# Scores of the 16-head cross attentions contracted over 64 rows, two row halves into two banks

## The diff under test

In the layers with two parts per unit, the score matmul of part k takes only rows 64k to 64k+63 of the queries and the keys, and so one row half of TensorE's array. For layer 10 the four heads of a part already lie in those rows. For layer 4 the heads are dealt out anew: each unit gets four heads from either row half, which permutes the heads in `kheads1`, in the columns of the value weights and their bias, and in the rows of the output weights (one block of `out_t`, now computed in four pieces of 32 columns, each written to its own 32 partitions). The key product on GpSimd is made in two halves, and GpSimd copies the value bias into the new order.

```diff
--- before.py
+++ after.py
@@ -89,6 +89,11 @@
         + ["l3a_bq", "l3a_bk", "l3x_fmb", "l3x_sign", "eps", "tiny", "unround"])
 VEC = {n: i for i, n in enumerate(VECS)}
 assert len(VECS) <= 128
+
+
+def by_slot(columns):
+
+    return columns.rearrange("p (k b c) -> p b k c", k=2, b=2)
 
 
 def heads_of(chunk, heads=HALF):
@@ -419,12 +424,18 @@
 
 
         value_bias2 = sb("value_bias2", [M, P])
+        value_bias1 = sb("value_bias1", [P, P])
         OUT_GROUPS = ((3, range(0, 2)), (5, range(2, 6)), (4, range(6, 10)), (2, range(10, OUT_BLOCKS)))
 
         def out_pe(pe, n):
             loaded(pe, "out_t")
             b, blocks = OUT_GROUPS[n]
             for i, blk in enumerate(blocks):
+                if blk == OUT_AT["l1x_o"]:
+                    for r, c in enumerate((0, 2, 1, 3)):
+                        mm = nc.tensor.matmul(bank[b][32 * r:32 * r + 32, P * i:P * i + P],
+                                              w("out_t", P * blk + 32 * c, P * blk + 32 * c + 32), centre, start=True, stop=True)
+                    continue
                 mm = nc.tensor.matmul(bank[b][:, P * i:P * i + P], w("out_t", P * blk, P * blk + P), centre, start=True, stop=True)
             if n == 0:
                 nc.tensor.matmul(bank[b][0:M, 2 * P:3 * P], vec("l2x_vb").broadcast_to([P, M]), centre, start=True, stop=True)
@@ -536,7 +547,7 @@
             pe.wait_ge(sig("ctx_vals_kept"), 1)
             for j in range(CHUNKS):
                 rows = rows_of(j)
-                nc.tensor.matmul(bank[j // 4][0:rows, P * (j % 4):P * (j % 4) + P], ctx_rep[:, P * j:P * j + rows], w("l1x_v"),
+                nc.tensor.matmul(bank[j // 4][0:rows, P * (j % 4):P * (j % 4) + P], ctx_rep[:, P * j:P * j + rows], by_slot(w("l1x_v")),
                                  start=True, stop=True)
             nc.tensor.matmul(bank[1][0:M, 2 * P:3 * P], ctx_sb, centred_w("l2x_v"), start=True, stop=True).then_inc(sig("ctx_products"), 1)
 
@@ -589,7 +600,7 @@
             ins.then_inc(sig("ctx_vals_kept"), 1)
 
         def ctx_late_dve(dve):
-            loaded(dve, "l1x_vb")
+            dve.wait_ge(sig("ctx_ones"), 1)
             dve.wait_ge(sig("ctx_products"), 4)
             dve.wait_ge(sig("ctx_zeroed"), 2)
             for n in range(2):
@@ -599,7 +610,7 @@
                         vals1[0:rows, n, js, :, 0:8],
                         bank[k][0:rows, 0:P * nj].rearrange("p (j g) -> p j g", j=nj)[:, :, 64 * n:64 * n + 64]
                         .rearrange("p j (h d) -> p j h d", d=8),
-                        w("l1x_vb")[0:rows, 64 * n:64 * n + 64].rearrange("p (h d) -> p h d", d=8).unsqueeze(1)
+                        value_bias1[0:rows, 64 * n:64 * n + 64].rearrange("p (h d) -> p h d", d=8).unsqueeze(1)
                         .broadcast_to([rows, nj, HALF, 8]), ALU.add).then_inc(sig("ctx_vals1_biased"), 1)
             nc.vector.tensor_tensor(vals2[:, 0:P], bank[1][0:M, 2 * P:3 * P], value_bias2[:, :], ALU.add).then_inc(sig("ctx_vals2_kept"), 1)
 
@@ -607,6 +618,8 @@
 
             nc.gpsimd.memset(vals1[:, :, :, :, :].rearrange("p n j h d -> p (n j h d)"), 0.0).then_inc(sig("ctx_zeroed"), 1)
             nc.gpsimd.memset(vals3[:, :, :, :, :].rearrange("p n j h d -> p (n j h d)"), 0.0).then_inc(sig("ctx_zeroed"), 1)
+            loaded(pool, "l1x_vb")
+            nc.gpsimd.tensor_copy(value_bias1[:, :].rearrange("p (b k c) -> p b k c", b=2, k=2), by_slot(w("l1x_vb"))).then_inc(sig("ctx_ones"), 1)
             nc.gpsimd.memset(vals2[:, P:P + 1], 1.0).then_inc(sig("ctx_ones"), 1)
             loaded(pool, "packmask")
             nc.gpsimd.tensor_copy(ident16[:, :], ident).then_inc(sig("consts"), 1)
@@ -615,8 +628,11 @@
 
         def ctx_late_pool(pool):
             pool.wait_ge(sig("ctx_kept"), 3)
-            nc.gpsimd.tensor_tensor(kheads1[:, :, :], keys1[:, :].unsqueeze(1).broadcast_to([P, 16, M]),
-                                    w("hm8").unsqueeze(2).broadcast_to([P, 16, M]), ALU.mult).then_inc(sig("kheads1"), 1)
+            for half in range(2):
+                heads = w("hm8").rearrange("p (k b h) -> p b k h", k=2, b=2)[:, half]
+                nc.gpsimd.tensor_tensor(kheads1[:, 8 * half:8 * half + 8, :].rearrange("p (k h) m -> p k h m", k=2),
+                                        keys1[:, :].unsqueeze(1).unsqueeze(1).broadcast_to([P, 2, 4, M]),
+                                        heads.unsqueeze(3).broadcast_to([P, 2, 4, M]), ALU.mult).then_inc(sig("kheads1"), 1)
             pool.wait_ge(sig("ctx_kept"), 2)
             for n in range(2):
                 nc.gpsimd.tensor_tensor(kheads3[:, 8 * n:8 * n + 8, :], by_rep(feats3[:, n, :]),
@@ -709,9 +725,11 @@
                         v = a.parts * u + k
                         if v >= len(a.score_banks):
                             a.wait(pe, "less_max", v - len(a.score_banks) + 1)
+
+                        rows = slice(64 * k, 64 * k + 64) if a.parts == 2 else slice(0, P)
                         for blk, h0, nh in a.blocks(half, k):
                             at = M * (h0 % PART)
-                            mm = nc.tensor.matmul(a.scores(v)[:, at:at + M * nh], qT[:, blk, P * t:P * t + P], a.kheads[:, h0:h0 + nh, :],
+                            mm = nc.tensor.matmul(a.scores(v)[:, at:at + M * nh], qT[rows, blk, P * t:P * t + P], a.kheads[rows, h0:h0 + nh, :],
                                                   start=True, stop=True)
                         mm.then_inc(sig("cross_scores"), 1)
                 if beside:
@@ -848,7 +866,7 @@
                     norm_dve(dve, st, a.layer, centred_b(a.bias), st.acc)
 
         l0x = Cross("l0x", 1, 8, PART, 64, kheads0, vals0, 4, 4, NT, (0, 1), (5, 6), [("kheads0", 1)],
-                    [("ctx_vals_kept", 1), ("ctx_ones", 3)],
+                    [("ctx_vals_kept", 1), ("ctx_ones", 4)],
                     "l0x_bout")
 
         def pre_pe(pe, layer):
@@ -1497,7 +1515,7 @@
         def l1a_pool(pool):
             l1f_weights_pool(pool)
 
-        l1x = Cross("l1x", 4, 16, HALF, 8, kheads1, vals1, 1, 1, NT, (0, 1, 2), (3, 6), [("kheads1", 1)], [("vals1", 4)], "l1x_bo")
+        l1x = Cross("l1x", 4, 16, HALF, 8, kheads1, vals1, 1, 1, NT, (0, 1, 2), (3, 6), [("kheads1", 2)], [("vals1", 4)], "l1x_bo")
 
         def l1x_pe(pe):
             loaded(pe, "l1x_q")
```

## The program it belongs to

```python
HEADS, D_K = 16, 8
q_ = (q @ Wq.T + bq).reshape(B, Sq, HEADS, D_K).transpose(0, 2, 1, 3)
k_ = (k @ Wk.T + bk).reshape(B, Sk, HEADS, D_K).transpose(0, 2, 1, 3)
v_ = (v @ Wv.T + bv).reshape(B, Sk, HEADS, D_K).transpose(0, 2, 1, 3)
scores = jnp.einsum('bhqd,bhkd->bhqk', q_, k_) / jnp.sqrt(jnp.float32(D_K))
attn = jax.nn.softmax(scores, axis=-1)
ctx = jnp.einsum('bhqk,bhkd->bhqd', attn, v_)
concat = ctx.transpose(0, 2, 1, 3).reshape(B, Sq, D)
return concat @ Wo.T + bo
```

## The kernel as it stood

| | |
|---|---|
| time, median of 3 runs | 346.07 us (346.0 to 346.83) |
| span of the profiled execution, slowest core | 343.2 us (cores 340.5 to 343.2) |
| TensorE matmul busy | 307.3 us, 90% |
| VectorE busy | 185.1 us, 54% |
| ScalarE busy | 169.2 us, 49% |
| GpSimd busy | 65.0 us, 19% |
| score matmuls, L714, all three cross attentions | 72 records, 19.1 us busy, mean 383 ns |
| chain that ended last, by engine | PE 51%, issue 23%, DVE 12% |
| mean granted clock of cores | 0.985 to 1.000 |

### One profiled run, no edit

How to read it: one execution, slowest core, us unless ns; L and a number is a source line. 1 busy time by engine, 2 the same in 40 slices (tenths; PEclk the granted TensorE clock), 3 DMA queues, 4 the chain that set the end, 5 groups by cost and what they waited for, 6 DMA issues and landing times.

```text
span 343.2 us, 5274 instructions; the slowest of 8 cores (340.5 to 343.2 us)
## 1 busy us (share of the span) xinstructions
PE 307.3 (90%) x1957; PEld 195.0 (57%) x1957; DVE 185.1 (54%) x394; ACT 169.2 (49%) x347; POOL 65.0 (19%) x85
## 2 busy tenths in 40 slices
PE   6898799999988799899998899988897897899887
PEld 2477688455453345564665668734454457546685
DVE  0744573575674767767685197249332118624452
ACT  1555543556434757666675455536742552233412
POOL 1552298006699000000000000000000017000000
PEclk9999999999999989999999999999999999899999
DMA  7995000000000000000000370000000000000000
GB/s 160 310 323 208 1 3 1 0 2 0 0 0 1 2 0 3 0 2 2 2 1 3 97 292 2 2 0 1 2 0 0 0 2 0 3 0 2 0 2 8
DMA packets 2329, 12.31 MB, mean 36 GB/s; under 512 B 512, under 2 KB 640, under 8 KB 1920
## 3 DMA queue, kind: packets, MB, share of 16 engines
q1 hardware_dynamic: 2304, 11.98, 11.0%
HBM read 11.91 MB, written 0.07 MB: 35 GB/s over the span
## 4 chain that ended last, share of the span: by engine, by line
PE 51%; issue 23%; DVE 12%; ACT 5%; POOL 4%; DMA 3%; SPq 1%; POOLq 0%; DVEq 0%; ACTq 0%
PE psum L778 5%; PE psum L1348 5%; PE psum L1329 3%; PE psum L1228 3%; PE psum L714 3%; PE psum L983 3%; PE psum L1409 3%; POOL big L1105 3%; DMA w_sb<-in_weights 3%; PE psum L727 2%; PE psum L221 2%; PE psum L1332 2%; PE psum L233 2%; PE psum L2067 2%; POOL big L1118 2%
## 5 line engine op out<-in xcount | busy, mean ns | idle before, releaser
L221 PE MATMUL psum<-ident 128*128 128x512 bf16 x192 | 51.0, 382 | 0.0
L1470 DVE TENSOR_REDUCE negmax<-psum 128x1 f32<-128x384 f32 (+3 forms) x48 | 28.6, 597 | 12.5 <-PE psum L1332 12.3
L983 PE MATMUL psum<-x_pad,w_sb 128*128 128x512 f32 x64 | 29.3, 598 | 0.5 <-DVE big L1055 0.5
L1437 ACT ACTIVATE expd<-psum,negmax 128x384 f32<-128x384 f32 (+3 forms) x41 | 21.1, 540 | 14.7 <-DVE negmax L1470 14.5
L221 PEld LDWEIGHTS psum<-ident 128*128 128x128 bf16 x192 | 18.6, 99 | 15.8 <-issue 1.1
L1775 POOL MEMSET big<- 128x4 f32 x1 | 0.1, 104 | 114.2 <-DVE x_pad L282 114.2
L778 PE MATMUL psum<-vals,probT 128*128 128x27 f32 (+7 forms) x148 | 20.5, 276 | 0.0
L824 DVE TENSOR_REDUCE smax<-psum 128x4 f32<-128x308 f32 x28 | 13.2, 472 | 12.4 <-PE psum L714 12.4
L778 PEld LDWEIGHTS psum<-vals,probT 128*128 128x128 f32 (+1 forms) x148 | 18.4, 191 | 2.1 <-issue 2.0
L714 PE MATMUL psum<-kheads,qT 128*128 128x308 f32 (+1 forms) x72 | 19.1, 383 | 0.3
L1105 POOL TENSOR_TENSOR big<-big 128x512 f32<-128x512 f32 x10 | 14.4, 1456 | 24.8 <-DVE big L1082 24.8
(11 more groups left out here) (383 smaller groups left out, 648.8 us busy)
## 6 DMA issues: line engine op xcount, KB each, us to landing
w_sb<-in_weights SPq DMA_DIRECT2D x1, 3264.0 KB, 11.6
w_sb<-in_weights SPq DMA_DIRECT2D x1, 2048.0 KB, 18.2
w_sb<-in_weights SPq DMA_DIRECT2D x1, 1104.0 KB, 21.5
w_sb<-in_weights SPq DMA_DIRECT2D x1, 896.0 KB, 9.5
w_sb<-in_weights SPq DMA_DIRECT2D x1, 832.0 KB, 23.0
w_sb<-in_weights SPq DMA_DIRECT2D x1, 720.0 KB, 24.0
w_sb<-in_weights SPq DMA_DIRECT2D x1, 704.0 KB, 11.4
ints_sb<-in_ints SPq DMA_DIRECT2D x1, 512.0 KB, 11.8
```

Source lines behind the costliest of these rows:

```text
L221: nc.tensor.matmul(bank[b].rearrange("p (n c) -> p n c", n=4), ident16[:, :], ident16[:, :].unsqueeze(1).broadcast_to([P, 4, P]), start=Tr ...
L983: nc.tensor.matmul(bank[n], w("l0f_w1", 512 * e + P * blk, 512 * e + P * blk + P), x_all, start=True, stop=True)\
L1437: ins = nc.scalar.activation(l1a_exp[u % 3][:, keys * n:keys * n + keys], bank[u % 3][:, keys * n:keys * n + keys], ACT.Exp, bias=negmax[u ...
L1470: nc.vector.tensor_reduce(negmax[u % 3][:, 0:nh], bank[u % 3][:, 0:nh * keys].rearrange("p (h k) -> p h k", h=nh), X, ALU.max, negate=True ...
```

## A guess before measuring

The prediction took TensorE's scores to pace layer 4's last four units, with VectorE waiting. Its terms, 1.4 - 0.2 - 0.1 - 0.15, gave about 1.0 us less: 345.1 us, range 343.9 to 346.6.

## On the chip

The kernel now needs 5.4% more time.

The changed kernel took 364.8 us (median of 4 runs, 363.74 to 366.23), against 346.45 us for the kernel before in the same runs: a ratio of 1.0542, with a 95% interval of 1.0489 to 1.0595. It is 5% slower.

What follows compares the result with a forecast made beforehand.

Steps and rivals of the forecast that it cites:

- scores set the pace of layer 4's later units: Layer 4's score loop: TensorE paces the last four of eight units, scores holding it 1.12 us while VectorE idles 0.81.
- two record times: Layer 4, each unit: if row tiles run side by side, scores need 0.56 us instead of 1.12.
- The switch: Each unit goes from the full array to the 64-row form and back, an estimated 0.1 us per change.
- The saving: Layer 4, last four units: 0.56 - 0.2 = 0.36 us saved per unit, within VectorE's slack of 0.81.
- The prediction's sum for the layer: Layer 4: 4 x 0.36 = 1.4 us saved, less about 0.2 for changes of array form in the filling.
- The permuted output weights: Ahead of layer 1: eight small records in place of two, costing perhaps 0.15 us.
- the switch in layer 10: Layer 10, two units: no gain, as the fourth score matmul waits for VectorE, and 0.1 us lost.
- the expected gain: Whole kernel: 1.4 - 0.2 - 0.1 - 0.15, about 1.0 us less.
- Its rival for a slower time: Halves don't overlap; ten units at 0.2 us plus 0.15 make about 347.8 us; slower by over 0.3%: 0.13.

## Review

### Why the prediction was wrong

The main cause: in layer 4 the 64-row score matmuls bring TensorE's granted clock down from 2.4 to 1.2 GHz on some cores of every execution. It falls while the pipeline fills, around 200 us, and stays down until the layer ends near 241 us (on two of the three cores that fell in the profiled execution, and by their spans on 2 to 7 of 8 cores in each). A fallen core takes 49.0 us from the query projection of layer 4 to the first product of layer 5, where a core that keeps its clock takes 30.8 in the same execution; it ends at about 361 us instead of 341, and the slowest core is the time. This is shown by runs: with layer 4's scores over all 128 rows and everything else of the change in place the kernel took 347.8 us; with only the four units of the filling over all rows, 346.2 us; with both halves' matmuls put into the same row half, so that nothing overlapped, the clock still fell and it took 368.3 us; with full-row matmuls of half the columns, which left TensorE idle for longer, the clock held and it took 344.7 us. Whether the half rows themselves do it, or the changes of array form that come with them, these runs do not separate.

Step by step:

- That scores set the pace of layer 4's later units and the change removes half of that was right in kind. The prediction had two record times, 0.56 us, in place of four, 1.12. On a core at full clock the scores hold TensorE for 0.72 us, the first change of array form included. The page "TensorE: Matmul & The Clock Gate" of the Trainium skill states in "Part 3: Packing small matmuls — row/col tiling" that matmuls in different row groups run concurrently; the trace agrees, with four records in a merged 0.79 us.
- The switch was put at an estimated 0.1 us. Serial 64-row pairs made a unit 2.95 us instead of 2.70, so two switches cost 0.25 us. The Trainium skill's page "TensorEngine Tiling (Array Packing)", under "Key Properties", says that a change of tiling mode drains TensorE; these 0.25 us a unit agree with that, though the trace shows the cost and not the drain.
- The saving was put at 0.36 us for each of four units. It measured 0.26 (2.70 less 2.44). Layer 4 as a whole gave 0.71 us where the clock held, and 1.05 us with full rows in the filling, where the 64-row form has nothing to give and costs switches. The prediction's sum for the layer was 1.2.
- The permuted output weights were put at 0.15 us and measured 0.34, since TensorE now waits for their copy; the switch in layer 10 was put at 0.1 us and measured 0.20. So with the clock held these terms leave 0.71 - 0.34 - 0.20, or 0.17 us gained on such a core, not 1.0. By the whole time it is no gain at all: with layer 4's scores over all rows, everything but layer 4's split cost 0.9 us, more than the 0.71. Most or all of the expected gain would have gone even without the fall.
- The step that failed outright was one that was not taken. The prediction counted record times at the full clock and never asked whether the clock would be granted with half of the array's rows in use. Its rival for a slower time, that the halves would not overlap and only switches remain (347.8 us; its own terms, ten units at 0.2 and 0.15, come to 348.2 with nothing hidden), was another mechanism and did not happen: they overlap.
- The first explanation after the result, that overlapping halves the streaming time and leaves the engine too little to do, fell too. In the 8 us of the filling TensorE was busy for 7.73 us in the kernel before, which kept the clock, and for 7.72 us with the 64-row matmuls in series, which lost it. The Trainium skill's "TensorE: Matmul & The Clock Gate", Part 1, says that a hardware block sets the clock by how busy TensorE has been recently. The busy time of the profile is not that measure here: equal busy times ended in different clocks, and what differed was the rows in use and the changes of form.

Open: what exactly is weighed when the clock is granted was not separated: rows in use, work done in the array, or the changes of array form, which every kernel that fell in layer 4 had and the one with half the columns had not. Neither 64-row matmuls nor changes of form are enough by themselves: layer 3 of every kernel here has some fifty 64-row bf16 matmuls (64x512 and shorter) among full and 32-column ones, TensorE is busy for 61.7 of 66 us there (126 to 192 us, core 3 of the kernel before), and the clock is full in that stretch on all eight cores of that kernel. The low level also outlasts the 64-row matmuls: on one fallen core of the changed kernel the last of them ran from 221 to 223 us and the clock came back at about 241, with TensorE busy nearly all the time. Why some cores fall and others don't in one execution isn't settled, as the set changes from one execution to the next. Of the 0.9 us that the kernel with the split in layer 10 alone lost, the stretch ahead of layer 1 (0.34) and that of layer 10 (0.20) account for 0.54; a short fall of the clock near 317 us added 0.8 us to layer 10 on three of its eight cores, and 1.0 us on one core of the kernel before, and a single profile of each does not show whether the change has a part in that.

### What to carry to other kernels

Before moving matmuls into 64-row tiles, look at the granted clock and at how TensorE waits around them: with half of the rows in use, a stage that kept the full clock before may lose it, and on this kernel that cost 18 us where the tiles save 1. Use them where the stage is dense, and leave the filling of a pipeline, which VectorE paces anyway, in the full form: that alone brought the kernel from 364.8 to 346.2 us. It is no faster for it than the kernel before (ratio 0.9989, 0.9968 to 1.0009), so here the tiles were not worth their side costs. Count two changes of array form per group (0.25 us here) and whatever the new order costs elsewhere, and judge by the spans of all cores, since the slowest one decides.

### What the runs showed of the hardware

- Matmuls over 64 rows in a stage with waits kept TensorE's clock up less well than full ones, at equal busy time (7.72 and 7.73 of 8 us): with serial 64-row scores 22 of 40 core executions ended above 355 us, with full-row scores of half the length none of 64 did. The changes of array form came with the 64 rows in every such run.
- Once at 1.2 GHz with scores in 64-row form, the clock stayed there for about 40 us, in which the profile has TensorE nearly always busy, the last 18 of them after the last 64-row matmul. With full-row scores in the later units it returned within two units.
- Short falls to 1.2 GHz, of 3 to 4 us, come in the kernel before as well: four times, on three of its eight cores, none of them in layer 4.
- Row tiles run side by side in f32 too, where each matmul is two records: two such matmuls held the engine for 0.72 us instead of 1.12, so the second one does not wait for both records of the first.
- A change between the 64-row and the full form costs about 0.12 us (0.25 for two).
